# A second copy of four weight blocks' high halves, in product banks, and block 1's split after tile 1's sort

### What is the reference?

```python
# r_sequence_ids (1024, 200) int32; emb_table (12500, 512), proj_w (512, 12500), proj_b (12500,) float32
valid = sequence_ids < emb_table.shape[0]
safe_ids = jnp.where(valid, sequence_ids, 0)
seq_emb = emb_table[safe_ids] * valid[..., None].astype(emb_table.dtype)
denom = jnp.maximum(valid.sum(axis=1, keepdims=True).astype(seq_emb.dtype), 1.0)
logits = seq_emb.sum(axis=1) / denom @ proj_w + proj_b      # (1024, 12500)
```

### What does the change do?

ScalarE gets a new function, `open_high`: for blocks 0 to 3 it copies the high half from SBUF into product banks 0 to 3, in two pieces of two banks, each piece after VectorE has used that piece of the block before. `w_low` then takes its second operand from the banks for these blocks, and reads only the raw block from SBUF. In VectorE's order block 1's split moves behind tile 1's sort. ScalarE's order of diagonals and high halves changes with it, and the first product waits until all four blocks are split.

```diff
--- before.py
+++ after.py
@@ -83,7 +83,7 @@
     assert all(at % CH == 0 for pair in ON_PE for at in pair)
 
     GATHER_LEAD = 5
-    LATE_LOAD, REST_FIRST_AT = 7, 18
+    LATE_LOAD, REST_FIRST_AT, OPENED = 7, 18, SPLIT - 1
 
     def column_due(c):
 
@@ -234,6 +234,8 @@
         s_bias = [sem(f"bias_loaded{i}") for i in range(BIAS)]
         s_w_hi = sem("w_hi_ready")
         s_w_lo = sem("w_lo_ready")
+        s_opened = sem("high_halves_in_banks")
+        s_half_low = sem("half_blocks_low_ready")
         s_product = sem("products_done")
         s_moved_by_act = sem("banks_freed_by_act")
         s_moved_by_dve = sem("banks_freed_by_dve")
@@ -415,6 +417,16 @@
                 act.wait_ge(s_raw[raw_slot[q]], 16 * raw_turn[q])
                 nc.scalar.activation(w_hi[:, q % SPLIT], raw(q), ACT.Copy).then_inc(s_w_hi, 1)
 
+            def open_high(q):
+
+                act.wait_ge(s_w_hi, q + 1)
+                for h in range(2):
+                    if q:
+                        act.wait_ge(s_w_lo if h else s_half_low, q)
+                    at = h * (K // 2)
+                    nc.scalar.activation(acc[:, at:at + K // 2, 0:BW], w_hi[:, q % SPLIT, at:at + K // 2].bitcast(F32),
+                                         ACT.Copy).then_inc(s_opened, 1)
+
             def mean_high(t):
                 act.wait_ge(s_turned, t + 1)
                 if t == TILES // 2:
@@ -438,17 +450,23 @@
                 clear(g)
             nc.scalar.activation(rest_rows[:], zero[:, 0:1].to_broadcast([P, HID]), ACT.Copy).then_inc(s_rest_zeroed, 1)
             w_high(0)
+            open_high(0)
             act.wait_ge(s_masks, 2)
             for c in pe_columns[0][0:8]:
                 diagonal(c)
             w_high(1)
             act.wait_ge(s_bias_raw, 16 * len(PART_AT))
             nc.scalar.activation(bias_parts[:], bias_raw, ACT.Copy).then_inc(s_bias_hi, 1)
-            for c in pe_columns[0][8:]:
+            for c in pe_columns[0][8:13]:
                 diagonal(c)
             place(0)
+            open_high(1)
             w_high(2)
+            for c in pe_columns[0][13:]:
+                diagonal(c)
             w_high(3)
+            open_high(2)
+            open_high(3)
             mean_high(0)
             w_high(4)
             for r in range(UNITS):
@@ -592,10 +610,18 @@
             def w_low(q):
                 dve.wait_ge(s_w_hi, q + 1)
                 half = K // 2
-                dve.tensor_tensor(w_lo[:, q % SPLIT, 0:half], raw(q)[:, 0:half],
-                                  w_hi[:, q % SPLIT, 0:half].bitcast(F32), ALU.subtract)
-                dve.tensor_tensor(w_lo[:, q % SPLIT, half:], raw(q)[:, half:],
-                                  w_hi[:, q % SPLIT, half:].bitcast(F32), ALU.subtract).then_inc(s_w_lo, 1)
+                for h in range(2):
+                    at = h * half
+                    if q < OPENED:
+                        dve.wait_ge(s_opened, 2 * q + h + 1)
+                        high = acc[:, at:at + half, 0:BW]
+                    else:
+                        high = w_hi[:, q % SPLIT, at:at + half].bitcast(F32)
+                    low = dve.tensor_tensor(w_lo[:, q % SPLIT, at:at + half], raw(q)[:, at:at + half], high, ALU.subtract)
+                    if h:
+                        low.then_inc(s_w_lo, 1)
+                    elif q < OPENED:
+                        low.then_inc(s_half_low, 1)
 
             def move_out(r):
                 q, _ = units[r]
@@ -672,9 +698,9 @@
             dve.tensor_copy(need[:], rounds_f[:]).then_inc(s_need, 1)
             dve.wait_ge(s_need, 1)
             w_low(0)
-            w_low(1)
             for r in range(ROUNDS):
                 sort(1, r)
+            w_low(1)
             dve.wait_ge(s_bias_hi, 1)
             dve.tensor_tensor(bias_parts[low], bias_raw[low], bias_parts[low], ALU.subtract)
             dve.tensor_tensor(bias_raw[lowest], bias_raw[lowest], bias_parts[lowest], ALU.subtract).then_inc(s_bias_parts, 1)
@@ -784,6 +810,8 @@
                 if r + TURN_AHEAD in joined[1:]:
                     turn(joined.index(r + TURN_AHEAD))
                 q, t = units[r]
+                if r == 0:
+                    pe.wait_ge(s_w_lo, OPENED)
                 if r == first_unit[q]:
                     pe.wait_ge(s_w_lo, q + 1)
                 if r >= BANKS:
```

### Where does the old version spend its time?

The page is one execution under the profiler, slowest core; times in us unless marked ns, Lnnn a source line. Parts: engine busy times, 40 slices in busy tenths (PEclk is TensorE's granted clock), DMA queues, the critical chain, the costliest instruction groups (busy, mean ns, idle before and its releaser), DMA issues.

```text
span 641.6 us, 7583 instructions
## 1 busy us (share of the span) xinstructions
PE 609.1 (95%) x2602; PEld 476.1 (74%) x2602; DVE 407.9 (64%) x723; ACT 137.6 (21%) x153; POOL 233.6 (36%) x227
## 2 busy tenths in 40 slices
PE   1878799989999999999999999999999999999997
PEld 0326558777778787788788788888888888888886
DVE  7977958989878898697786454333333333344442
ACT  7605426132122131300200221110011111211210
POOL 5777777777764767566550000000000000000000
PEclk9999989999999999999999999999999999999999
DMA  9979999999998999798793398454555555566632
GB/s 311 388 259 331 380 390 293 373 329 318 315 296 298 305 291 313 236 323 249 236 341 121 97 288 260 127 173 161 177 176 177 176 177 176 171 185 201 223 127 103
DMA packets 77703, 158.31 MB, mean 247 GB/s; under 512 B 9287, under 2 KB 65042, under 8 KB 77658
## 3 DMA queue, kind: packets, MB, share of 16 engines
q1 hardware_dynamic: 60378, 110.30, 50.7%
q0 software_dynamic: 17280, 47.47, 23.2%
HBM read 115.70 MB, written 51.20 MB: 260 GB/s over the span
## 4 chain that ended last, share of the span: by engine, by line
PE 75%; DVE 13%; DMA 6%; issue 5%; ACT 1%; DVEq 1%; POOL 0%; POOLq 0%; ACTq 0%
PE acc L801 70%; DVE sums L539 5%; DMA rows<-in_L_rec_emb_table_dram,index 4%; PE turned L757 2%; DMA w_raw<-in_L_rec_proj_w_dram 2%; DVE w_lo L597 2%; DVE key L496 1%; DVE w_lo L595 1%; DVE top L492 1%; PE acc L806 1%; ACT w_hi L416 1%; DVE stage L609 1%; PE turned L749 1%; DVE mean L584 0%; PE turned L732 0%
## 5 line engine op out<-in xcount | busy, mean ns | idle before, releaser
L347 POOL DMA_INDIRECT rows<-in_L_rec_emb_table_dram,index x208 | 224.1, 1077 | 95.7 <-issue 58.1
L801 PE MATMUL acc<-w_hi,mean_hi 128*128 128x500 f32 x800 | 224.4, 402 | 0.8 <-ACT mean_hi L422 0.8
L609 DVE TENSOR_TENSOR stage<-acc,bias_sb 128x500 f32<-128x500 f32 x162 | 109.3, 676 | 179.4 <-PE acc L801 179.3
L801 PE MATMUL acc<-w_hi,mean_lo 128*128 128x500 f32 x800 | 213.8, 389 | 0.3 <-DVE mean_lo L589 0.3
L801 PE MATMUL acc<-w_lo,mean_hi 128*128 128x500 f32 x800 | 214.0, 389 | 0.0
L801 PEld LDWEIGHTS acc<-w_hi,mean_lo 128*128 128x128 f32 x800 | 150.1, 188 | 32.4 <-DVE mean_lo L589 1.6
L801 PEld LDWEIGHTS acc<-w_hi,mean_hi 128*128 128x128 f32 x800 | 150.2, 189 | 31.9 <-issue 4.3
L801 PEld LDWEIGHTS acc<-w_lo,mean_hi 128*128 128x128 f32 x800 | 150.2, 188 | 31.3
L539 DVE SCALAR_TENSOR_TENSOR sums<-rows,mask,sums 128x512 f32<-128x512 f32 x165 | 124.1, 752 | 8.8 <-DMA rows<-in_L_rec_emb_table_dram,index 0.6
L416 ACT ACTIVATE w_hi<-w_raw 128x2000 fp32r<-128x2000 f32 x39 | 72.9, 1875 | 236.3 <-PE acc L801 215.7
L595 DVE TENSOR_TENSOR w_lo<-w_raw,w_hi 128x1000 fp32r<-128x1000 f32 x39 | 46.5, 1193 | 13.4 <-ACT w_hi L416 13.3
(11 more groups left out here) (106 smaller groups left out, 180.9 us busy)
## 6 DMA issues: line engine op xcount, KB each, us to landing
out_dram<-stage SPq DMA_DIRECT2D x200, 250.0 KB, 3.8
w_raw<-in_L_rec_proj_w_dram SPq DMA_DIRECT2D x39, 1000.0 KB, 6.6
bias_sb<-in_L_rec_proj_b_dram SPq DMA_DIRECT2D x39, 250.0 KB, 4.9
raw_at_hi<-in_L_rec_proj_w_dram SPq DMA_DIRECT2D x4, 1000.0 KB, 11.1
rows<-in_L_rec_emb_table_dram,index POOLq DMA_INDIRECT x208, 5.8
raw_at_lo<-in_L_rec_proj_w_dram SPq DMA_DIRECT2D x3, 1000.0 KB, 13.7
stage<-in_L_rec_proj_w_dram SPq DMA_DIRECT2D x1, 1000.0 KB, 23.8
ids_sb<-in_r_sequence_ids_dram SPq DMA_DIRECT2D x1, 700.0 KB, 4.4
```

Source lines behind the costliest of these rows:

```text
L347: return pool.indirect_dma_start(out=dst, out_offset=None, in_=table, in_offset=bass.IndirectOffsetOnAxis(ap=column, axis=0), bounds_check ...
L609: dve.tensor_tensor(stage[:, g % STAGE, r - stores[g][0]], acc[:, r % BANKS, 0:BW], bias_sb[:, i % BIAS], ALU.add).then_inc(s_moved_by_dve, 1)
L801: last = nc.tensor.matmul(bank, first, second, start=part + k == 0, stop=part == 2 and k == K - 1 and not by_act[r])
```

### How long did it take before?

| | before |
|---|---|
| median of 3 runs | 643.04 us (642.8 to 643.11) |
| the profiled execution | 643.35 us |
| its span, first to last instruction | 641.6 us, mean granted TensorE clock 0.997 |
| busy: PE, DVE, ACT, POOL | 95%, 64%, 21%, 36% |
| first product begins | 51.48 us |
| the products of unit 8 and after, without a longer stop | from 89.30 us |

### What happened to the run time?

New time over old: 0.9966, so close to no change.

| | before | after |
|---|---|---|
| median | 642.92 us | 640.72 us (639.9 to 641.41, 6 runs) |
| ratio to the kernel before | | 0.9966, 95% interval 0.9956 to 0.9977 |
| profiled execution, its span | 643.35 us, 641.6 us | 641.41 us, 639.7 us |

What follows compares the result with a forecast made beforehand. Until about 90 us GpSimd's row of gathers was taken to set the end; 643.04 less 2.94 us of stretched gathers plus 0.4 for later subtractions gave 640.5 us, range 639.4 to 642.3.

Steps and rivals of the forecast that it cites:

- A gather that starts inside a subtraction of two SBUF operands is held, one with an operand in a bank is not: GpSimd's gathers: 1.00 us normally, held until 0.87 us past the subtraction's end; none with an operand in a product bank.
- 2.94 us leave the row of gathers: First four blocks' subtractions: the stretched gathers took 0.77, 0.91, 0.91 and 0.35 us over 1.00; this goes.
- three things that were to come earlier: Tile 0's mean, the load of block 7 (waits for tile 0's last gather) and tile 1's last rows; no sizes given.
- The row of gathers sets the end until about 90 us: GpSimd's gathers follow 0.30 us apart; TensorE's next product needs tile 1's last rows summed, which come from that row.
- The subtractions do not get longer, and the copies fit into ScalarE's idle time: 500 elements with a bank operand took 0.67 us, 1,000 without 1.19; eight ScalarE copies estimated at about 1 us each.
- Later subtractions hold gathers by more or less than before, put at 0.4 us of loss: Later blocks: gathers still stretched by 0 to 0.97 us a block, either way; 0.4 us added to the forecast.
- the forecast sum: Whole kernel: 643.04 - 2.94 + 0.4 = 640.5 us; faster by over 0.2% given 0.8.
- From 90 us on TensorE hardly waits, so the gain stays: TensorE after 90 us: hardly waits, so what is gained before stays to the end.
- The strongest way to the slower side: Copies and waits hold VectorE, or block 1's late split delays a load: 3 us cancel, 4 give 644 us; slower 0.06.

Runs made afterwards that it cites:

- the repeated profile: The changed kernel run once more without an edit, beside the old order with operands in the banks: 640.47 us, ratio 0.9959 (0.9945 to 0.9972).

### Why was the prediction right, and where its steps missed?

The changed kernel takes 640.72 us against 642.92, ratio 0.9966 (0.9956 to 0.9977); forecast were 640.5 us and a gain of over 0.2%. The main cause is the one that was forecast. Before, the gathers that began during the subtractions of the first four blocks were held until 0.87 us past the end of a subtraction, 2.94 us in all, in a row of gathers that sets the end until about 89 us. With the second operand in a product bank none is held. Put back in SBUF in the changed kernel, that operand alone brings 2.00 us of held gathers back, and the time to a ratio of 0.9986 (0.9977 to 0.9994).

1. *A gather that starts inside a subtraction of two SBUF operands is held, one with an operand in a bank is not.* Right. Before, the row of the timeline is 1.91 us for the gather of 21.53 us; after, all gathers between 19 and 40 us take 0.99 to 1.03 us. The Trainium skill, "SBUF — State Buffer", section "Who interferes with whom", says that a VectorE instruction with two SBUF inputs contends with a GpSimd instruction that reads SBUF, and that one with at most one SBUF input, outside the modes that use both ports, does not. By that rule all eight subtractions stop contending; the traces agree, with 0.35 to 0.91 us of hold before and none after. They do not agree for VectorE's row sums, which have two SBUF inputs as well and held no gather (at most 1.01 us); there the measurement decides.

2. *2.94 us leave the row of gathers.* Right in size: the last gather of tile 1 starts 3.33 us earlier (83.16 to 79.83 us), TensorE resumes 3.08 us earlier (89.30 to 86.22). The difference to 2.94 is a hold of 0.14 us by the bias's split that is gone too, and a little less hold later. Of the three things that were to come earlier by it, one did not. Tile 0's mean came 1.86 us earlier (49.24 to 47.38 us) and the first product 1.85 (51.48 to 49.63), less than the 3.14 us by which tile 0's last gather started earlier (43.41 to 40.27). The load of block 7, which waits until the rows of that gather have landed, hardly moved. It is issued at, before and then after:

```profile
46.16 0.37 SPq L283 DMA_DIRECT2D raw_at_hi<-in_L_rec_proj_w_dram  x1
```

```profile
46.09 0.37 SPq L285 DMA_DIRECT2D raw_at_hi<-in_L_rec_proj_w_dram  x1
```

So these rows landed at about 46.1 us in both, 2.7 us after the start of their gather before and 5.8 after. For tile 0 the transfers, not the row of gathers, set the last landing; what held them was not tested. Tile 1's last rows did land 3.08 us earlier (88.70 to 85.62 us).

3. *The row of gathers sets the end until about 90 us.* Right as to the root. With GpSimd's gathers made late by fills, 5.05 us at the last one, TensorE resumed 5.21 us later and the kernel took 4.9 to 5.3 us more than the changed one. The path was too narrow, though. The prediction had the last rows of tile 1 alone; with the fills (and with the order alone, from 78.85 us on) the chain ran over a weight block's load, ScalarE's diagonal matrix and 16 sums without a wait from 83.37 us on, a second way from the same row of gathers.

4. *The subtractions do not get longer, and the copies fit into ScalarE's idle time.* Right: 1,192 ns for a subtraction with the operand in a bank against 1,193 to 1,196 without; 1,000 ns for a copy. ScalarE is busy for 7.9 us more, and VectorE waited for a copy once by 1.24 us, at a place where it had stood 1.17 us before without a releaser that the trace names.

5. *Later subtractions hold gathers by more or less than before, put at 0.4 us of loss.* Wrong in sign, and small: gathers that start between 42 and 84 us were held 4.53 us in all before and 4.36 after.

6. *The order of the splits was given no price.* This step failed. The order alone, on the kernel before, gained 0.17% (ratio 0.9983, 0.9973 to 0.9993): the gathers then start later inside the subtractions and are held 1.92 us instead of 2.94. With the operands in the banks nothing is held in either order, and the old order still was 1.28 us slower (641.75 against 640.47 us in one comparison). That loss lies after 86 us, in TensorE's waits for VectorE's means of later tiles, 4.8 instead of 3.3 us. Why these move is not settled, and that the order as such moves them is not shown: before the change, with the same old order and the operands in SBUF, the two waits in question were 0.36 and 0.73 us, and only with the operands in the banks 1.26 and 1.10. So the forecast sum came out for two reasons: of a gain of 0.34 to 0.41%, about 0.24% is had by the operands in the banks alone (ratios 0.9975 and 0.9976), the rest needs the new order too.

7. *From 90 us on TensorE hardly waits, so the gain stays.* Right for the changed kernel, but not in general. From the product at which TensorE resumes to the last instruction 552.3 us passed in the kernel before and 552.3 in the repeated profile of the changed one; with the operand back in SBUF, the order alone and the fills it was 552.4, 552.7 and 552.1. Whatever lead or delay stood at that product thus stood at the end, within 0.4 us. Three profiles differ. In the first profile of the changed kernel it was 553.5: there 1.55 us went to a half-clock period of 3.41 us that fell into products, where the granted clock of the stretch from 130 to 134 us was 0.57. With the old order and the operands in the banks it was 553.7 and 557.4, and 0.24% arrived of a lead of 3.1 to 3.4 us (0.5%): the waits for tile means took back about half. By the medians the changed kernel gained 2.2 us, and 2.9 in the repeated comparison, of the 3.08 us by which TensorE resumed earlier.

The strongest way to the slower side, that copies or late splits hold up VectorE or a load, did not happen: with the copies and the order but the operand in SBUF the kernel was as fast as with the order alone (0.9986 and 0.9983).

### What carries over to other kernels?

Where GpSimd's descriptor work for gathers is the row that sets the end, look for gathers that take longer than their usual time and for what VectorE was doing when they began; moving one of the two SBUF operands of a long `tensor_tensor` into an idle PSUM bank took the hold away at no cost in VectorE's time, for eight ScalarE copies of 1.00 us each. Before paying for copies, try the order: moving one split changed how far into the subtractions the gathers began, and with it a third of the hold. And price a lead at the next limit as well as at the one that is relieved, since a lead of 3 us at 86 us became 1.6 to 2.9 us at the end.

### What did the runs show of the hardware that was not expected?

- Not every VectorE instruction with two SBUF tensors holds a gather. The row sums (`scalar_tensor_tensor`, rows and sums both in SBUF, 752 ns each) had 77 gathers of the kernel before start inside them, and none took longer than 1.01 us; the splits (`tensor_tensor`, 1,193 ns) held 21 of their 26. Timelines of VectorE, then of GpSimd, before:

```profile
198.92 3.32 DVE L539 SCALAR_TENSOR_TENSOR sums<-rows,mask,sums 128x512 f32<-128x512 f32 x4
```

```profile
199.86 1.00 POOL L347 DMA_INDIRECT rows<-in_L_rec_emb_table_dram,index  x1 [6.89 <-DVE sums L539]
201.17 1.00 POOL L347 DMA_INDIRECT rows<-in_L_rec_emb_table_dram,index  x1 [0.30 <-issue]
```

- A gather after a GpSimd fill whose end is waited for began 0.79 to 0.90 us after the fill, where it begins 0.30 us after another gather.
- A half-clock period of 3.41 us cost 1.55 us in products. In the repeated profile of the changed kernel it fell at 50 to 54 us, ahead of a wait, and the span was 1.1 us shorter.
- Rows do not land a fixed time after their gather starts. The last ones of tile 0 landed at about 46.1 us whether the gather started at 43.41 us or at 40.27; those of tile 1 landed 3.08 us earlier for a start 3.33 us earlier.
